# A gated cross-attention and expert layer: the router as 16 query columns beside the experts' weights

**Profile.** The page is one execution under the profiler, slowest core; times in us unless marked ns, Lnnn a source line. Parts: engine busy times, 40 slices in busy tenths (PEclk is TensorE's granted clock), DMA queues, the critical chain, the costliest instruction groups (busy, mean ns, idle before and its releaser), DMA issues.

```text
span 524.4 us, 7792 instructions
## 1 busy us (share of the span) xinstructions
PE 510.5 (97%) x2798; PEld 443.9 (85%) x2798; DVE 354.6 (68%) x765; ACT 276.4 (53%) x510; POOL 257.1 (49%) x209
## 2 busy tenths in 40 slices
PE   8999999999999999999999999999999999998995
PEld 7888888888888888878898899989999898987983
DVE  5887744477999478958739565754747656475287
ACT  6666666577555275355546646462554635444140
POOL 2223557084691000294735819659195692945500
PEclk9999999999999999999999999999999999999998
DMA  6889650114296977977795421904619064120103
GB/s 217 265 261 346 260 181 0 41 41 142 98 320 191 372 284 254 360 270 258 264 337 195 158 95 57 322 24 158 244 61 319 24 237 165 61 81 21 61 20 140
DMA packets 48565, 94.49 MB, mean 180 GB/s; under 512 B 2944, under 2 KB 21504, under 8 KB 48400
## 3 DMA queue, kind: packets, MB, share of 16 engines
q1 hardware_dynamic: 46800, 88.49, 48.6%
q10 hardware_dynamic: 1728, 5.52, 3.0%
HBM read 75.12 MB, written 18.87 MB: 179 GB/s over the span
## 4 chain that ended last, share of the span: by engine, by line
PE 76%; DVE 9%; DMA 6%; ACT 4%; issue 2%; POOL 1%; SPq 0%; DVEq 0%; ACTq 0%
PE ps L1541 19%; PE ps L1432 17%; PE ps L1464 14%; PE ps L1560 13%; PE ps L1502 5%; PE ps L1522 4%; PE ps L1531 3%; DMA art_raw<-in_a_t 2%; DMA g_scratch<-a 2%; DVE ring L963 2%; DMA xbuf<-in_x 1%; DVE xs L963 1%; PE ps L1549 1%; ACT ring L641 1%; DVE a L1121 1%
## 5 line engine op out<-in xcount | busy, mean ns | idle before, releaser
L1464 PE MATMUL ps<-ring,lhs 128*128 128x512 f32 x672 | 153.8, 390 | 0.0
L1464 PEld LDWEIGHTS ps<-ring,lhs 128*128 128x128 f32 x672 | 126.0, 188 | 26.6 <-issue 0.5
L1541 PE MATMUL ps<-art,xnt 128*128 128x288 f32 x768 | 109.8, 300 | 2.2 <-DVE xnt L963 2.1
L1541 PEld LDWEIGHTS ps<-art,xnt 128*128 128x128 f32 x768 | 104.8, 191 | 3.9 <-DVE xnt L963 2.6
L1432 PE MATMUL ps<-wq,wk 128*128 128x512 f32 x384 | 87.4, 389 | 0.4 <-ACT wq L671 0.4
L1432 PEld LDWEIGHTS ps<-wq,wk 128*128 128x128 f32 x384 | 71.9, 188 | 15.6 <-issue 0.5
L1560 PE MATMUL ps<-bt,zs 128*128 128x512 f32 x294 | 72.9, 395 | 0.0
L517 POOL TENSOR_TENSOR cn<-cn_raw,cn 128x512 fp32r<-128x512 f32 x32 | 41.3, 1313 | 52.4 <-ACT cn L641 52.4
L1560 PEld LDWEIGHTS ps<-bt,zs 128*128 128x128 f32 x294 | 53.8, 188 | 10.4
L517 POOL TENSOR_TENSOR lhs<-lraw,lhs 128x512 fp32r<-128x512 f32 x24 | 38.8, 1649 | 30.8 <-DVE lraw L963 16.9
L963 DVE TENSOR_TENSOR ring<-bq,ring 128x512 fp32r<-128x512 f32 x40 | 39.7, 1019 | 16.1 <-ACT ring L641 16.1
(11 more groups left out here) (154 smaller groups left out, 763.4 us busy)
## 6 DMA issues: line engine op xcount, KB each, us to landing
bq<-in_ctx_t SPq DMA_DIRECT2D x8, 1024.0 KB, 9.4
g_scratch<-a SPq DMA_DIRECT2D x8, 1024.0 KB, 7.6
xt<-in_x_t SPq DMA_DIRECT2D x8, 1024.0 KB, 7.5
gb<-g_scratch SPq DMA_DIRECT2D x8, 1024.0 KB, 9.7
xs<-in_x SPq DMA_DIRECT2D x16, 512.0 KB, 4.3
cn_raw<-in_ctx SPq DMA_DIRECT2D x16, 512.0 KB, 8.0
out_x<-xs SPq DMA_DIRECT2D x32, 256.0 KB, 2.1
xbuf<-in_x ACTq DMA_DIRECT2D x10, 512.0 KB, 4.1
```

What stands on the lines that cost most here:

```text
L1464: last = nc.tensor.matmul(ps[:, s % 2 * 4 + b, :], lhs[m][:, a, k, b * P:(b + 1) * P], ring[:, k, c, :], start=(k == 0 and q == 0), stop=( ...
L1541: last = nc.tensor.matmul(ps[:, 2 * i + h, 0:ZC], xnt[i][:, a, k, :], art[:, c, k, h, :], start=(n < 2), stop=(n >= 46))
```

**Old kernel.**

| what | value |
|---|---|
| time, median of 3 | 526.74 us (525.16 to 528.47) |
| the profiled execution's own time | 526.23 us |
| its span in the trace | 524.4 us |
| TensorE products (PE) busy | 510.5 us, 97% of the span |
| VectorE (DVE) busy | 354.6 us, 68% |
| ScalarE (ACT) busy | 276.4 us, 53% |
| GpSimd (POOL) busy | 257.1 us, 49% |
| expert products, line 1541, 768 of 288 columns | 109.8 us busy |
| chain that ended last, by engine | PE 76%, DVE 9%, DMA 6%, ACT 4% |
| granted TensorE clock, mean | 0.994 of full speed |

**Task.**

```python
x = x + tanh(g_xattn) * xattn(layernorm(x), ctx, Wq, bq, Wk, bk)   # softmax attention, 16 sequences of 128
h = layernorm(x)
q = einsum('bsd,rd->bsr', h, Wq_w)            # router query: 16 numbers for each token
scores = einsum('bsr,er->bse', q, keys)       # 64 scores, one for each expert
top_vals, top_idx = top_k(scores, 16)
gate = softmax(top_vals), placed on 64 experts
z = einsum('bsd,nd->bsn', h, A_w)             # 512 = 64 experts x rank 8
out = einsum('bsn,on->bso', z * gate, B_w) * 2
x = x + tanh(g_ffn) * out
```

**Patch.** The router's first matrix goes beside the experts' columns as it is, transposed: 16 columns, 8 for each half, so that an expert product has 256 + 8 = 264 columns and gives the token's 16 query numbers. For each tile ScalarE copies the query out (`take_q`), TensorE transposes it (`turn_q`), ScalarE copies the transposed query (`take_qt`), and TensorE multiplies it with the keys (`router_scores`, one product in full float32 of 16 rows and 64 columns); `top_scores` waits for that. The early products of the router's matrices become eight transposes. The new steps stand at other places of the order in the first, the middle and the last pairs. The semaphores of the context loads are five in place of sixteen.

```diff
     NE = keys_t.shape[1]
     RANK = NB // NE
     RD = keys_t.shape[0]
-    ZC = NB // 2 + NE // 2
     SCALE = float(D) ** -0.5
     SCALING = 32 / 16
     EPS = 1e-5
...
         def at(name, kb, shape, dt=f32):
             return nc.alloc_sbuf_tensor_at(name, shape, dt, offset=BASE + int(kb * 1024))
 
+        ZC = NB // 2 + RD // 2
         small_at = [204.0]
 
         def little(name, shape, dt=f32):
...
         sc = at("sc", 62, [P, 4, NE])
         gate = at("gate", 63, [P, 2, NE])
         art = at("art", 64, [P, 2, KD, 2, ZC], f32r)
-        art_raw = at("art_raw", 82, [P, KD, 2, ZC])
+        art_raw = at("art_raw", 80.5, [P, KD, 2, ZC])
         xnt = [at(f"xnt{i}", (100, 192)[i], [P, 2, KD, P], f32r) for i in range(2)]
         xt0 = at("xt0", 100, [P, KD, 2 * P])
         xn = at("xn", 108, [P, D])
...
         kb_part = little("kb_part", [P, 1])
         kb_junk = little("kb_junk", [P, KD])
         c_cols = little("c_cols", [P, NT])
+        q_rows = at("q_rows", 98, [P, 2, RD])
+        q_cols = at("q_cols", 97, [RD, 2, P])
         rs_work = little("rs_work", [P, 2, NT])
         rs1 = little("rs1", [P, NT])
         rs2 = little("rs2", [P, 2])
...
                              "v12_set"))
         o11_set, o22_set, o21_set, o12_set = (sem(n) for n in ("o11_set", "o22_set", "o21_set", "o12_set"))
         o11_st, o22_st, o21_st, o12_st = (sem(n) for n in ("o11_st", "o22_st", "o21_st", "o12_st"))
-        dve_self, pool_self, act_self = sem("dve_self"), sem("pool_self"), sem("act_self")
+        q_set, qt_done, qt_set, rs_done = (sem(n) for n in ("q_set", "qt_done", "qt_set", "rs_done"))
+        dve_self, pool_self = sem("dve_self"), sem("pool_self")
 
         block = ctx_mgr.enter_context(nc.Block())
 
...
                 for h in range(2):
                     act.wait_ge(xnt_done, 4 * p + 2 * i + h + 1)
                     copy(xnt[i][:, 0, 4 * h:4 * h + 4, :].rearrange("p k t -> p (k t)"), ps[:, xt_bank(p, i) + h, :], xnt_hi)
+
+            def take_q(p, i):
+                act.wait_ge(z_done, 2 * p + i + 1)
+                if p > 0:
+                    act.wait_ge(qt_done, 2 * (p - 1) + i + 1)
+                copy(q_rows[:, i, :].rearrange("p (c e) -> p c e", c=2), ps[:, 2 * i:2 * i + 2, NB // 2:ZC], q_set)
+
+            def take_qt(p, i):
+                act.wait_ge(qt_done, 2 * p + i + 1)
+                if p > 0:
+                    act.wait_ge(rs_done, 2 * (p - 1) + i + 1)
+                copy(q_cols[:, i, :], ps[0:RD, 2 * i, 288:288 + P], qt_set)
 
             def exp_top(p, i):
                 act.wait_ge(top_done, 2 * p + i + 1)
...
                     take_cb(0)
                     exp(0)
                     act.wait_ge(r_done, 1)
-                    copy(art[:, 0, :, :, NB // 2:ZC], ps[:, 1, :].rearrange("p (k c e) -> p k c e", k=KD, c=2), r_hi)
+                    copy(art[:, 0, :, :, NB // 2:ZC], ps[:, 1, 0:KD * RD].rearrange("p (k c e) -> p k c e", k=KD, c=2), r_hi)
                 if s + 1 < NS:
                     split_right(s + 1, 2)
                 if s < NT - XEARLY:
...
                     act.wait_ge(zc_raw, 2 * q + 2)
                     copy(z_to[:, ZS1:ZS4 + 1, 0].rearrange("p m k t -> p m (k t)"),
                          z_raw[:, ZS1:ZS4 + 1, 1].rearrange("p m k t -> p m (k t)"), zc_hi)
+                if p < NPAIR:
+                    take_q(p, 0)
+                    take_qt(p, 0)
                 if p + 1 < NPAIR:
                     square(p + 1, 0)
                     square(p + 1, 1)
                 if p == NPAIR - 1:
                     exp_top(p, 0)
+                    take_q(p, 1)
+                    take_qt(p, 1)
                     exp_top(p, 1)
                 if p >= 1:
                     act.wait_ge(o_done, o_count(q, P1))
...
                     split_bt(P4)
                 if p + 1 < NPAIR:
                     normalize(p + 1, 0)
+                    take_q(p, 1)
                 if p == 0:
+                    take_qt(p, 1)
                     split_bt(P3)
                 if p >= 1:
                     act.wait_ge(o_done, o_count(q, P7))
...
                         act.wait_ge(o22_set, q)
                     copy(o_e[:], ps[:, o_banks(P7, q), :], oe_set)
                 if p < NPAIR - 1:
+                    if p > 0:
+                        take_qt(p, 1)
                     exp_top(p, 1)
                 if 1 <= p < NPAIR - 2:
                     split_cn(p + 2, 0)
...
 
             def top_scores(p, i):
                 n = 2 * p + i
-                dve.wait_ge(z_done, n + 1)
-                own.done(nc.vector.tensor_copy(sc[:, 0, :].rearrange("p (c e) -> p c e", c=2),
-                                               ps[:, 2 * i:2 * i + 2, NB // 2:ZC]))
+                dve.wait_ge(rs_done, n + 1)
+                own.done(nc.vector.tensor_copy(sc[:, 0, :], ps[:, 2 * i, 416:416 + NE]))
                 own.done(nc.vector.max(top8[:, 0:8], sc[:, 0, :]))
                 nc.vector.tensor_scalar(neg_top[:], top8[:, 0:1], -1.0, None, ALU.mult).then_inc(top_done, 1)
                 own.done(nc.vector.match_replace(sc[:, 1, :], top8[:, 0:8], sc[:, 0, :], LOW))
...
                     softmax_head(0)
                     dve.wait_ge(tanh_done, 1)
                     dve.wait_ge(r_hi, 1)
-                    tt(art[:, 1, :, :, NB // 2:ZC], ps[:, 1, :].rearrange("p (k c e) -> p k c e", k=KD, c=2),
+                    tt(art[:, 1, :, :, NB // 2:ZC], ps[:, 1, 0:KD * RD].rearrange("p (k c e) -> p k c e", k=KD, c=2),
                        f(art[:, 0, :, :, NB // 2:ZC]), ALU.subtract).then_inc(r_lo, 1)
                 if s + 1 < NS:
                     split_right(s + 1, 2)
...
                 if part[-1] == 47:
                     last.then_inc(z_done, 1)
 
+            def turn_q(p, i):
+
+                pe.wait_ge(q_set, 2 * p + i + 1)
+                nc.tensor.transpose(ps[0:RD, 2 * i, 288:288 + P], q_rows[:, i, :], ident[:]).then_inc(qt_done, 1)
+
+            def router_scores(p, i):
+                pe.wait_ge(qt_set, 2 * p + i + 1)
+                nc.tensor.matmul(ps[:, 2 * i, 416:416 + NE], q_cols[:, i, :], kt[:], start=True, stop=True)\
+                    .then_inc(rs_done, 1)
+
             def transpose_z(p, i):
                 pe.wait_ge(zg_set, 2 * p + i + 1)
                 for k in range(KB):
...
                         scores(0)
                         pe.wait_ge(rk_in, 32)
                         for c in range(KD):
-                            last = nc.tensor.matmul(ps[:, 1, c * NE:(c + 1) * NE], rw[:, c * P:(c + 1) * P], kt[:],
-                                                    start=True, stop=True)
+                            last = nc.tensor.transpose(ps[:, 1, c * RD:(c + 1) * RD], rw[:, c * P:(c + 1) * P],
+                                                       ident[0:RD, 0:RD])
                         last.then_inc(r_done, 1)
                     if s == 11 and k == 2:
                         transpose_probs(0)
...
                 if p >= 1:
                     pe.wait_ge(zr_set, 2 * q + 2)
                 attend(p + 1, 0)
+                turn_q(p, 0)
                 if p == 0:
                     pe.wait_ge(c12_set, Q4 * NPR)
                 if p >= 2:
                     pe.wait_ge(o21_set, q)
                 attend(p + 1, 1)
+                router_scores(p, 0)
                 if p >= 1:
                     if p >= 2:
                         pe.wait_ge(o12_set, q)
...
                 if p == 0:
                     pe.wait_ge(pt_lo, 2)
                     scores(2)
+                    turn_q(0, 1)
                 if p >= 1:
                     pe.wait_ge(x1_set, 2 * (p + 1) + 2)
                     out_product(q, P7)
+                    turn_q(p, 1)
                     out_product(q, P2)
+                    router_scores(p, 1)
                     pe.wait_ge(op1_set, q + 1)
                     out_product(q, P6)
                 pe.wait_ge(zg_set, 2 * p + 1)
                 transpose_xn(p + 1, 0)
+                if p == 0:
+                    router_scores(0, 1)
                 if p >= 1:
                     pe.wait_ge(oe_set, q + 1)
                     out_product(q, P5)
...
             q = p - 1
             pe.wait_ge(xnt_lo, 4 * p + 4)
             experts_in(p, 0)
-            experts_in(p, 1)
+            experts_in(p, 1, range(0, 16))
+            turn_q(p, 0)
+            experts_in(p, 1, range(16, 32))
+            router_scores(p, 0)
+            experts_in(p, 1, range(32, 48))
             pe.wait_ge(o12_set, q)
             out_product(q, P1)
+            turn_q(p, 1)
             pe.wait_ge(zr_set, 2 * q + 2)
             out_product(q, P7)
+            router_scores(p, 1)
             pe.wait_ge(o21_set, q)
             out_product(q, P2)
             transpose_z(p, 0)

...
```

(8 more changed lines are left out.)

**Outcome.** The kernel now needs 1.4% more time.

The changed kernel takes 533.45 us (median, 533.23 to 536.07) against 526.89 us: ratio 1.0137, 95% interval 1.0092 to 1.0182. It is slower by 6.6 us; I had forecast 527.5 us in a range of 524.0 to 530.5. The profiled execution took 533.23 us, with a span of 531.4 us (524.4 before).

The account below looks back on a forecast made before the run. TensorE was taken to set the pair loop's time. Terms of -7.8, +5.4, +0.8, +0.8 and +2.0 us gave +1.2 us, less about 0.4 us hidden: 527.5 us, range 524.0 to 530.5.

Parts of the forecast that it names:

- a gain of 2.4 us: TensorE over the kernel: 7.8 us saved on expert products less 5.4 us for added transposes and router products, net about -2.4 us.
- a transpose of 0.11 us: TensorE, each of 16 tiles: turning the query adds 0.11 us, priced from eight transposes in 0.87 us.
- the late scores of the first pair: First pair: the second tile's scores come about 1 us later, where TensorE already waits 1.86 us for ScalarE; +0.8 us.
- the longer end of the kernel: Kernel's end: last scores about 3.1 us later, VectorE's closing chain has only 0.85 us of idle time; about +2.0 us.
- one product from 16 rows: TensorE, each of 16 tiles: the full-precision router product of 64 columns costs about 0.23 us, from 16 passes in about 2.0 us.
- the early key products: Before the first softmax's probabilities: they shrink by about 1 us, but TensorE waits 1.29 us just behind, so nothing was counted.
- The narrower columns: Expert products on TensorE: 264 columns in place of 288, about 0.43 ns a column, save about 7.8 us over 768 products.
- bubbles: Middle pairs: ScalarE's copies fit behind other products; +0.8 us allowed for small idle gaps at 32 new waits.

**Why the prediction was wrong.**

**The main cause.** The kernel became 6.6 us slower where I had forecast 0.8 us, and the largest single cause is that the new router steps cost TensorE more than the narrower products give back, about 10.7 us against 8.9 us. I had summed them to a gain of 2.4 us. The expert products fell by 8.9 us (109.8 to 100.9 us busy; I had said 7.8). For each of 16 tiles came a transpose of 0.11 us, as forecast, and a product with the keys that cost about 0.56 us: 0.36 us itself, and 0.2 us on the products behind it (1.58 us where six of them take 1.39 us elsewhere). That is about 16 x 0.67 = 10.7 us. So the term that should have carried a gain carried a loss of about 1.8 us. The reason is the 16 rows: with the query and the keys padded by zeros to 128 rows, every wait in its place, that product cost 0.17 us, a middle pair 31.8 us in place of 32.4 us, and the kernel 531.09 us in place of 533.45 us. The whole kernel gained only 2.4 us, and part of the reason shows: in the padded kernel's profiled execution the clock fell at the start of the last pair, which took 1.5 us (64 expert products in 9.54 us in place of 8.00 us). The rest of the loss comes from the clock, the late scores of the first pair and the longer end of the kernel, told below.

**The step that failed: one product from 16 rows priced at 0.23 us.** I took it from sixteen such passes that ran back to back in the kernel before, 2.00 us in all (two of them are 0.25 us, not 0.23 us, a slip of 0.3 us in the sum). There each stands beside its like. Between products of 128 rows the loader waited 0.36 us and began as the neighbour ended; then the neighbour behind had to wait for its own load. In this kernel's streams the weights of the next product are loaded under the one that runs (48 expert products in 5.80 us, with loads of 0.19 us each); the lone product from 16 rows gave that up on both sides. The Trainium skill ("TensorE: Matmul & The Clock Gate", section "LDWEIGHTS (loading the stationary operand)") says that a load's time goes by its columns and not by its rows. The profile agrees as far as it goes: one load takes 0.18 us with 16 rows and 0.19 us with 128. What differed was whether it was hidden.

**Second step that failed: the early key products "count for nothing".** The change replaces sixteen early passes by eight short transposes. I argued that TensorE waits for the probabilities of the first softmax anyway, so less work ahead of the wait is worth nothing. It was worth less than nothing: the wait grew from 1.29 to 2.89 us, and behind it the granted clock was at half (1.2 in place of 2.4 GHz) for some 3 us. 60 products took 15.2 in place of 13.65 us. With sixteen passes back in that wait, whose results nobody reads, the clock stayed full, and a kernel with the padded product and earlier scores in the first pair went from 527.73 to 526.27 us. The fall isn't certain: the kernel before with the same eight transposes, and no other change, kept its full clock in the profiled execution, behind 2.65 us of idle time, and its median of 527.12 us can't be told from the kernel before. The Trainium skill (same page, "Part 1: The HAM clock gate") says that the engine's default is the throttled clock and that activity releases it; the traces fit this in so far as the filled waits kept the clock (granted 1.00), and bare ones lost it in some executions and kept it in others. They add that a fall costs its time even where the wait ahead of it cost nothing.

**A term too small: the late scores of the first pair, forecast at +0.8 us.** The second tile's router product stood behind the next attention scores and a set of transposes; VectorE waited 1.7 us for it, ScalarE's normalizing came behind that, and TensorE waited 3.25 us in place of 1.86 us. The first pair became 2.1 us longer (23.9 to 26.0 us). With that product moved forward, and no other change, the kernel took 531.55 us, 1.9 us less. Behind the longer wait the clock fell here too, which cost another 1.3 us in the second pair (31.1 us; 29.7 us with idle passes in the waits).

**What was right.** The narrower columns (0.43 ns a column from the two widths in the trace; it came out 0.48), the transpose, and the end: the last scores come 3.3 us later behind the last expert product (3.1 us forecast), VectorE's closing chain has no room for it, and from the end of the last expert product to the end of the kernel 26.8 us became 29.1 us, +2.3 us against +2.0 us forecast. New waits by themselves cost next to nothing in the middle pairs: with all of them in place, but 128 rows, a pair was 0.3 us shorter than before, which is what my sum without bubbles would have given. Part of the loss was hidden by luck: in its profiled execution the kernel before loses about 1.8 us to a clock fall at the start of its last pair (96 expert products in 14.5 us in place of 12.7), and the changed kernel doesn't.

**The account.** With 128 rows, the earlier scores and the filled wait together the kernel takes 526.27 us, against 526.7 us before (ratio 0.9986, 0.9966 to 1.0006). So these three repairs, 7.2 us together, make up the whole 6.6 us, and the idea itself comes out even: what the columns save (8.9 us) the transposes (1.8 us), the padded products (some 0.23 us each, 3.7 us) and the tail (2.3 us) nearly take; this sum is worked out from the rows and not run by itself. Alone they brought 2.4 us, 1.9 us and (both waits filled) 0.6 us; the first two together 5.7 us. The padding alone lost 1.5 us of its gain to the clock at the last pair, by its trace; how the rest splits between interplay and the scatter of up to 2 us with which the profiled executions reach the slot products (233.3 to 235.3 us) stays open.

**What to carry to other kernels.**

Price a small product in a stream of large ones by the load of its weights as well as by its columns: if its rows differ from its neighbours', look whether the load ahead of it and the one behind it are hidden, and try it padded to the neighbours' shape. Before taking work off the engine that sets the time, look whether a wait follows: if that wait can't shrink, the work saved there is idle time, and the clock may be lost behind it. A step that moves a result behind other work has to be checked at the first and the last turn of a loop, where the order differs and nothing hides it.

**What was not expected of the hardware.**

A product from 16 rows cost 0.36 us between products of 128 rows, and 0.17 us when padded to 128 rows, eight times the weights. Sixteen passes that nobody reads, put into a wait, made a kernel 1.5 us faster, through the clock. And behind an idle time of 2 to 3 us the same engine sometimes kept 2.4 GHz (2.65 us, in the kernel before with its early work shortened) and sometimes fell to 1.2 GHz (2.1 us, at the last pair of the kernel before). Even the same wait did both: behind 1.89 us at the last pair's start the clock fell with the padded product alone, and stayed full with all three repairs.
